# Last layers in other pieces: groups 0 to 7 in two chunks of four, the last chunk's pair features in two parts of 64 columns

### What does this kernel compute?

```python
e = jnp.stack([tbl_0[ids[:, 0]], ..., tbl_38[ids[:, 38]]], axis=1)      # 1024 x 39 x 32
conv1 = einsum('bid,bjd,ijk->bkd', e, e, W1.reshape(39, 39, 128))
hidden1, final1 = conv1[:, :64, :], conv1[:, 64:, :]
conv2 = einsum('bid,bjd,ijk->bkd', e, hidden1, W2.reshape(39, 64, 128))
z = jnp.sum(jnp.concatenate([final1, conv2], axis=1), axis=2)            # 1024 x 192
h = jnp.concatenate([z, dense_ctx], axis=1)                              # 1024 x 208
h = jnp.maximum(h @ W_top1 + b_top1, 0.0)                                # 512 wide
h = jnp.maximum(h @ W_top2 + b_top2, 0.0)                                # 256 wide
y = h @ W_top3
```

### Which lines change?

The chunks for pair features (`PAIRS`) and for the MLP (`TOPS`) become separate lists. Groups 0 to 7 form two chunks of four where they were one of eight; groups 8 to 15 keep one chunk, and its work is put behind groups 17 to 20 where it was behind 17 to 23; groups 16 to 27 stay as they were. The last four groups have one MLP still, but `conv2` and `final1` run twice, over 64 columns each, for groups 28 and 29 and for 30 and 31. The first of these is put in iteration 32 between the transposes of the hidden features of group 31 and that group's `gram`; on ScalarE its two copies stand between the copy of the transposed features and the copies to `pq` and `gq`. The two accumulation banks alternate by the running number of the accumulation. The sum of the two W1 halves for `final1` moves on VectorE from k=6 to k=2. The gathers have 128 indices each, as before.

```diff
-    CHUNKS = [(0, 8), (8, 16), (16, 24), (24, 28), (28, 32)]
-    NM = 2 + MC1 + MC2 + 1
+    NM = MC1 + MC2 + 1
+    def conv2_count(c):
+        return 2 * c + NM * sum(b <= PAIRS[c][0] for a, b in TOPS)
+    def mlp_count(c):
+        return 2 * sum(b <= TOPS[c][1] for a, b in PAIRS) + NM * c
...
-                if k == 6:
+                if k == 2:
                     dve.wait_ge(s_w1f, 32)
...
             for k in range(NK + 1):          # scalar engine
                 if k > 0:
                     copy_hidden(k - 1)
                     copy_hiddenT(k - 1)
                 if k < NK:
                     place_x(k)
+                else:
+                    behind(NK)
                 if k > 0:
                     copy_pg(k - 1)
-                behind(k)
+                if k < NK:
+                    behind(k)
             behind(NK + 1)
...
                 if k < NK:                   # tensor engine
                     transpose_x(k)
                     main(k, (3, 4))
+                else:
+                    behind(NK)
                 if k > 0:
                     gram(k - 1, 0)
                     gram(k - 1, 1)
...
-                behind(k)
+                if k < NK:
+                    behind(k)
             behind(NK + 1)
...
-CONV2_AT = [
-    [(9, 0, 5), (10, 5, 10), (11, 10, 15), (12, 15, 20)],
-    [(17, 0, 5), (18, 5, 10), (19, 10, 15), (20, 15, 20)],
-    [(25, 0, 10), (26, 10, 20)],
-    [(29, 0, 20)],
-    [(33, 0, 20)],
-]
-CONV2_ENDS = [12, 20, 26, 29, 33]
-FINAL1_AT = [13, 21, 27, 30, 33]
-MLP1_AT = [14, 22, 27, 30, 33]
-MLP2_AT = [15, 23, 28, 31, 33]
+PAIRS = [(0, 4), (4, 8), (8, 16), (16, 24), (24, 28), (28, 30), (30, 32)]
+TOPS = [(0, 4), (4, 8), (8, 16), (16, 24), (24, 28), (28, 32)]
+CONV2_AT = [[(5, 0, 20)], [(9, 0, 20)], [(17, 0, 10), (18, 10, 20)], [(25, 0, 10), (26, 10, 20)], [(29, 0, 20)], [(32, 0, 20)],
+            [(33, 0, 20)]]
+CONV2_ENDS = [at[-1][0] for at in CONV2_AT]
+FINAL1_AT = [6, 10, 19, 27, 30, 32, 33]
+MLP1_AT = [6, 10, 19, 27, 30, 33]
+MLP2_AT = [7, 11, 20, 28, 31, 33]
```

More of the change, by code:

```diff
@@ L138, in in_chunk, with in_top @@
         def in_chunk(c):
-            a, b = CHUNKS[c]
-            return (a % RING) * G, (b - a) * G
+            a, b = PAIRS[c]
+            top = max(a0 for a0, b0 in TOPS if a0 <= a)
+            return (a % RING) * G, (b - a) * G, a * G, (a - top) * G
+        def in_top(c):
+            a, b = TOPS[c]
+            return a * G, (b - a) * G
         def write_rows(engine, k):
@@ L187, in _ @@
                     write_rows(sp, 1)
-            sp.wait_ge(s_fc, NM * len(CHUNKS))
+            sp.wait_ge(s_fc, 2 * len(PAIRS) + NM * len(TOPS))
             sp.dma_start(out.rearrange("b o -> o b"), y_sb).then_inc(s_out, 16)
@@ L270, in copy_pg @@
                     if j == 0:
-                        for c, (a, b) in enumerate(CHUNKS):
+                        for c, (a, b) in enumerate(PAIRS):
                             if a <= k - RING < b:
-                                act.wait_ge(s_fin, NM * c + 2)
+                                act.wait_ge(s_fin, conv2_count(c) + 2)
                     src = bank_G[(NF * k + j) % 2][:, 0:(t1 - t0) * G4 * F].rearrange("p (s f) -> p f s", f=F)
@@ L280, in copy_pg, with finished @@
                     last.then_inc(s_pgc, 1)
-            def finished(c, n):
-                act.wait_ge(s_fin, NM * c + n + 1)
+            def finished(n):
+                act.wait_ge(s_fin, n + 1)
                 return bank_C[n % 2]
             def end_conv2(c):
-                at, n = in_chunk(c)
-                copy(c2_sb[:, 0:n], finished(c, 0)[0:K2, 0:n]).then_inc(s_fc, 1)
+                _, n, _, place = in_chunk(c)
+                copy(c2_sb[:, place:place + n], finished(conv2_count(c))[0:K2, 0:n]).then_inc(s_fc, 1)
             def end_final1(c):
-                at, n = in_chunk(c)
-                col = CHUNKS[c][0] * G
-                b = finished(c, 1)
+                _, n, col, _ = in_chunk(c)
+                b = finished(conv2_count(c) + 1)
                 copy(f1_sb[0:FIN1, col:col + n // 2], b[0:FIN1, 0:n // 2])
@@ L297, in end_mlp1 @@
             def end_mlp1(c):
-                at, n = in_chunk(c)
+                col, n = in_top(c)
                 if c == 0:
@@ L301, in end_mlp1 @@
                 for m in range(MC1):
-                    nc.scalar.activation(r1[:, m, 0:n], finished(c, 2 + m)[:, 0:n], ACT.Relu, bias=bt1_sb[:, m:m + 1]).then_inc(s_fc, 1)
+                    nc.scalar.activation(r1[:, m, 0:n], finished(mlp_count(c) + m)[:, 0:n], ACT.Relu, bias=bt1_sb[:, m:m + 1]).then_inc(s_fc, 1)
             def end_mlp2(c):
-                at, n = in_chunk(c)
-                col = CHUNKS[c][0] * G
+                col, n = in_top(c)
                 for m in range(MC2):
-                    nc.scalar.activation(r2[:, m, 0:n], finished(c, 2 + MC1 + m)[:, 0:n], ACT.Relu, bias=bt2_sb[:, m:m + 1]).then_inc(s_fc, 1)
-                copy(y_sb[:, col:col + n], finished(c, NM - 1)[0:1, 0:n]).then_inc(s_fc, 1)
+                    nc.scalar.activation(r2[:, m, 0:n], finished(mlp_count(c) + MC1 + m)[:, 0:n], ACT.Relu,
+                                         bias=bt2_sb[:, m:m + 1]).then_inc(s_fc, 1)
+                copy(y_sb[:, col:col + n], finished(mlp_count(c) + NM - 1)[0:1, 0:n]).then_inc(s_fc, 1)
             def behind(k):
-                for c, (a, b) in enumerate(CHUNKS):
+                for c, (a, b) in enumerate(PAIRS):
                     if k == CONV2_ENDS[c]:
@@ L316, in behind @@
                         end_final1(c)
[L317 to L320, removed]
+                    for t, (a0, b0) in enumerate(TOPS):
+                        if b0 == b and k == MLP1_AT[t]:
+                            end_mlp1(t)
+                        if b0 == b and k == MLP2_AT[t]:
+                            end_mlp2(t)
             for k in range(NK + 1):
@@ L374, in main, with copied @@
                     last.then_inc(s_main, 1)
+            def copied(n):
+                if n > 0:
+                    pe.wait_ge(s_fc, n)
             def conv2(c, fields):
-                at, n = in_chunk(c)
+                at, n, _, _ = in_chunk(c)
+                bank = bank_C[conv2_count(c) % 2]
                 if fields[0] == 0:
@@ L380, in conv2 @@
                         pe.wait_ge(s_w2, 16)
-                    else:
-                        pe.wait_ge(s_fc, NM * c)
-                    pe.wait_ge(s_pgc, NF * CHUNKS[c][1])
+                    copied(conv2_count(c) - 1)
+                    pe.wait_ge(s_pgc, NF * PAIRS[c][1])
                 for f in fields:
-                    last = matmul(bank_C[0][0:K2, 0:n], w2f[:, f, :], pq[:, f, at:at + n], f == 0, f == ILO - 1)
+                    last = matmul(bank[0:K2, 0:n], w2f[:, f, :], pq[:, f, at:at + n], f == 0, f == ILO - 1)
                 if fields[-1] == ILO - 1:
@@ L389, in final1 @@
             def final1(c):
-                at, n = in_chunk(c)
+                at, n, _, _ = in_chunk(c)
+                bank = bank_C[(conv2_count(c) + 1) % 2]
                 if c == 0:
                     pe.wait_ge(s_const, 2)
+                copied(conv2_count(c))
                 for f in range(THIRD):
                     for h in range(2):
-                        last = matmul(bank_C[1][64 * h:64 * h + FIN1, 0:n // 2], w1f[:, f, :],
+                        last = matmul(bank[64 * h:64 * h + FIN1, 0:n // 2], w1f[:, f, :],
                                       gq[:, f, at + h * n // 2:at + (h + 1) * n // 2], f == 0, f == THIRD - 1)
                 last.then_inc(s_fin, 1)
-            def copied(c, n):
-                pe.wait_ge(s_fc, NM * c + n)
             def mlp1(c):
-                at, n = in_chunk(c)
-                col = CHUNKS[c][0] * G
+                col, n = in_top(c)
                 if c == 0:
@@ L408, in mlp1 @@
                     cols = slice(m * P, (m + 1) * P)
-                    copied(c, max(2, 1 + m))
-                    matmul(bank_C[m % 2][:, 0:n], wt1c_sb[:, cols], c2_sb[:, 0:n], True, False)
-                    matmul(bank_C[m % 2][:, 0:n], wt1f_sb[:, cols], f1_sb[:, col:col + n], False, True).then_inc(s_fin, 1)
+                    bank = bank_C[(mlp_count(c) + m) % 2]
+                    copied(mlp_count(c) + max(0, m - 1))
+                    matmul(bank[:, 0:n], wt1c_sb[:, cols], c2_sb[:, 0:n], True, False)
+                    matmul(bank[:, 0:n], wt1f_sb[:, cols], f1_sb[:, col:col + n], False, True).then_inc(s_fin, 1)
             def mlp2(c):
-                at, n = in_chunk(c)
+                col, n = in_top(c)
+                second, third = mlp_count(c) + MC1, mlp_count(c) + MC1 + MC2
                 for m in range(MC2):
+                    bank = bank_C[(second + m) % 2]
                     for kc in range(MC1):
                         if m == 0:
-                            copied(c, max(3 + kc, 1 + MC1))
+                            copied(max(mlp_count(c) + kc + 1, second - 1))
```

(15 more changed lines are left out.)

### What did one profiled run look like?

The page is one execution under the profiler, slowest core; times in us unless marked ns, Lnnn a source line. Parts: engine busy times, 40 slices in busy tenths (PEclk is TensorE's granted clock), DMA queues, the critical chain, the costliest instruction groups (busy, mean ns, idle before and its releaser), DMA issues.

```text
span 497.3 us, 7057 instructions
## 1 busy us (share of the span) xinstructions
PE 420.2 (85%) x2304; PEld 220.9 (44%) x2304; DVE 292.0 (59%) x454; ACT 286.3 (58%) x915; POOL 314.5 (63%) x324
## 2 busy tenths in 40 slices
PE   0043578798778899899999999999999999999967
PEld 0001133343333255455554545555546555565556
DVE  3342537666677777667666767857666865756000
ACT  1002066658545577566776666677677664667742
POOL 4777777777777777777777777777777774000000
PEclk9998599979988899999999999999999999999979
DMA  8573778888788898888888888888788887760000
GB/s 241 116 201 85 189 205 249 218 230 239 208 211 233 225 257 225 229 233 241 226 223 244 227 238 246 242 229 238 230 241 225 256 230 216 243 221 3 0 1 0
DMA packets 43931, 99.64 MB, mean 200 GB/s; under 512 B 9803, under 2 KB 21973, under 8 KB 43766
## 3 DMA queue, kind: packets, MB, share of 16 engines
q1 hardware_dynamic: 32002, 90.37, 61.6%
q0 software_dynamic: 10240, 5.26, 8.3%
q10 hardware_dynamic: 1652, 3.56, 2.6%
HBM read 90.76 MB, written 8.39 MB: 199 GB/s over the span
## 4 chain that ended last, share of the span: by engine, by line
POOL 47%; PE 28%; issue 15%; DMA 4%; ACT 3%; SPq 1%; DVE 0%; ACTq 0%
POOL gath L160 47%; PE bank_H L336 12%; PE bank_C L336 10%; PE bank_G L336 5%; DMA xh<-xs_d 2%; DMA gath<-in_table,ids_sb 1%; PE bank_T L343 1%; ACT gq L235 1%; ACT pq L235 1%; SPq L182 1%; DMA base_sb<-in_base 1%; PE bank_X L351 1%; ACT xblk L235 0%; ACT top L235 0%; ACT hx L235 0%
## 5 line engine op out<-in xcount | busy, mean ns | idle before, releaser
L160 POOL DMA_INDIRECT gath<-in_table,ids_sb x320 | 314.3, 982 | 102.2 <-issue 97.2
L212 DVE TENSOR_TENSOR z<-op 117x512 f32<-117x512 f32 x448 | 281.7, 695 | 156.5 <-issue 102.1
L336 PE MATMUL bank_H<-z,w1s 117*64 117x512 f32 x896 | 230.4, 638 | 62.6 <-DVE z L212 62.1
L336 PEld LDWEIGHTS bank_H<-z,w1s 117*64 117x64 f32 x896 | 56.5, 141 | 166.2 <-issue 102.8
L336 PEld LDWEIGHTS bank_G<-xblk,hx 128*103 128x103 f32 x512 | 68.7, 171 | 51.8 <-issue 34.9
L235 ACT ACTIVATE hx<-bank_T 128x512 f32<-128x512 f32 x32 | 19.3, 602 | 118.1 <-PE bank_T L343 108.3
L336 PE MATMUL bank_G<-xblk,hx 128*103 128x156 f32 x512 | 85.2, 310 | 0.9 <-ACT hx L235 0.7
L235 ACT ACTIVATE gq<-bank_G 39x156 f32<-39x156 f32 (+5 forms) x288 | 80.3, 279 | 3.3
L235 ACT ACTIVATE xblk<-bank_X 32x156 f32<-32x156 f32 x256 | 74.3, 290 | 2.2
L235 ACT ACTIVATE pq<-bank_G 64x240 f32<-64x240 f32 (+1 forms) x192 | 64.5, 336 | 6.6 <-PE bank_G L336 2.5
L336 PE MATMUL bank_C<-pq,w2f 128*128 128x256 f32 (+1 forms) x200 | 38.5, 350 | 2.4 <-ACT gq L235 2.4
(11 more groups left out here) (19 smaller groups left out, 70.2 us busy)
## 6 DMA issues: line engine op xcount, KB each, us to landing
op<-xs_d SPq DMA_DIRECT2D x160, 468.0 KB
gath<-in_table,ids_sb POOLq DMA_INDIRECT x320
xh<-xs_d SPq DMA_DIRECT2D x32, 156.0 KB
xs_d<-gath SPq DMA_DIRECT2D x32, 140.0 KB
xs_d<-gath SPq DMA_DIRECT2D x32, 100.0 KB
w2f<-in_w ACTq DMA_DIRECT2D x1, 1280.0 KB, 8.9
wt_sb<-in_wt ACTq DMA_DIRECT2D x1, 512.0 KB, 11.5
xs_d<-gath SPq DMA_DIRECT2D x32, 15.0 KB
```

Source lines behind the costliest of these rows:

```text
L160: pool.indirect_dma_start(out=gath[:, k % NG, j, :], out_offset=None, in_=table, in_offset=bass.IndirectOffsetOnAxis(ap=ids_sb[:, k, j:j + ...
L212: nc.vector.tensor_tensor(z[:, n, cols], op[:, k % NO, a, cols], op[:, k % NO, b, cols], ALU.mult).then_inc(s_z, 1)
L336: return nc.tensor.matmul(dst, lhsT, rhs, start=first, stop=last)
```

### What were the times without the change?

| | |
|---|---|
| median of 3 runs | 501.45 us (500.46 to 501.55) |
| the profiled execution | 499.06 us, span 497.3 us |
| busy share of the span: TensorE, VectorE, ScalarE, GpSimd | 85%, 59%, 58%, 63% |
| chain of work that ended last, by engine | GpSimd 47%, TensorE 28%, issue 15%, DMA 4%, ScalarE 3% |
| TensorE busy and granted clock, 420 to 445 us | 24.96 of 25.00 us, 1.00 |
| TensorE busy and granted clock, 474.80 to 476.70 us | 1.88 of 1.90 us, 0.53 |
| TensorE busy and granted clock, 476.70 to 481.50 us | 2.29 of 4.80 us, 0.83 |
| TensorE busy and granted clock, 481.50 to 484.00 us | 2.45 of 2.50 us, 0.55 |
| TensorE busy and granted clock, 487.00 to 490.00 us | 2.54 of 3.00 us, 1.00 |

### What happened to the run time?

Run time went up by 1.9%.

The changed kernel takes 510.87 us (median of 4 runs, 509.4 to 512.11) against 501.5 us before: 1.0187 times the time before, 95% interval 1.0147 to 1.0227. It is slower by about 9.4 us, well outside the range of the prediction.

A forecast was written before the change was run, and what follows sets the result against it. Gathers pace the kernel up to 336.79 us, then TensorE's work sets the end. A gain of 0.5 to 0.7 us against a loss of about 1.3 us gave about +0.6 us: 502.1 us, range 499.8 to 504.2.

The forecast's parts named there:

- The gain ahead of the tail: MLP of groups 8 to 15 removed behind the last xh wait: of some 9 us only about 0.5 to 0.7 arrives.
- data for the groups behind it did hold TensorE back: TensorE can't run ahead of xh: at 12.5 us a group, group 25's xh is there at about 374.3 us.
- TensorE never idle from there to the last group: From the xh wait at 336.79 us until the last group, TensorE is never idle, so its work sets the end.
- the term for conv2 on 64 columns: At the end of the kernel, halved columns give an estimated 2.3 to 2.7 us for conv2, from 4.63 us at full clock.
- weight loads as the way to a slower end: If 64 columns leave conv2 bound by weight loads, it hardly shrinks: about 504 us; slower overall had chance 0.36.
- a low clock in both places: Both runs of conv2 and final1 at the end meet the low clock, each some 5 to 5.7 us.
- the end behind the gram: Behind the last gram, the end is 2.3 to 3.3 us shorter.
- a loss of about 1.3 us: Net at the kernel's end: the gram's release 3 to 4 us later against an end 2.3 to 3.3 us shorter.
- the first term: Last group: the added conv2 and final1 ahead of the gram make its release 3 to 4 us later.
- the second: Second term of the sum: the end behind the last gram gets 2.3 to 3.3 us shorter.

### Why was the prediction wrong?

Below, a pair is one run of conv2 (the second pair layer) and the final1 behind it; the early pair is the one that was added, for groups 28 and 29. The tail runs from the start of the last group's transposes of the hidden features to the end of the span.

**The gain ahead of the tail was forecast at 0.5 to 0.7 us, and nothing clear was measured.** The MLP of groups 8 to 15 did leave the stretch in which TensorE set the pace, and data for the groups behind it did hold TensorE back, as forecast; it now waits for xh as late as 405.36 us, where the last such wait before was at 336.79 us. (The forecast called TensorE never idle from there to the last group; four waits for ScalarE of 0.23 to 0.66 us stand there, and nothing hangs on them.) With the end of the kernel put back as it was, the new chunks of the first groups alone took 500.07 us, 0.9964 times before (0.9937 to 0.9991); of that gain, 1.07 us stand in the tail, where the gram ran at the higher clock. How much the chunks themselves brought is not settled, since the pace of the gathers varies by some 4 us from profile to profile. This half of the change has no part in the loss.

**The main cause: conv2 on half the columns does not get shorter, so the early pair is added work in the tail.** The step that failed is the term for conv2 on 64 columns, which the prediction put at 2.3 to 2.7 us by halving 4.63 us. It took 4.58 us at the full clock. An instruction of conv2 on 64 columns takes 113 ns, as on 128; with only 64 of the 128 weight columns, and all else equal, it took 59 ns. So in this kernel the load of 128 weight columns sets the pace from 128 moving columns down. The Trainium skill states in "TensorE: Matmul & The Clock Gate", section "LDWEIGHTS (loading the stationary operand)", that the time of a load goes by its columns, about P / 1.2 ns for P columns: an estimate of 107 ns for 128 columns and 53 ns for 64. At the full clock this case's traces agree for conv2, with 113 and 59 ns from instruction to instruction; at 0.50 of the clock conv2 took about 217 ns an instruction (8.70 us for 40, with the early pair one iteration sooner), and final1, whose loads have 64 columns in two halves, about 33 ns at the full clock, neither of which that figure gives.

The prediction had named weight loads as the way to a slower end, at about 504 us, but had not read it from the rows: conv2 of 256 columns took 4.48 us for 20 instructions, that of 128 columns 4.63 us for 40, and neither can show a floor below. With the clock held up, as told below, the kernel took 502.81 us, near that price; the rest of the 510.87 us it left out.

The early pair delays the gram by 6.64 - 1.35 = 5.29 us. Its place ahead of the gram is the smaller part of this: with the same pair moved behind the last gram, so that it runs while ScalarE copies, the last conv2 starts 10.88 us behind the transposes, against 12.58 us after the change and 7.29 us with the end put back. So 1.70 us go by the place, and 3.59 us of the pair stay on the path there too. That order took 500.89 us in place of 510.87 us mainly because it leaves no idle time ahead of the last conv2 and the clock stayed up: from the start of the last conv2 to the end it took 13.98 us in place of 19.54 us.

**The second cause: the clock behind the wait.** The prediction reckoned with a low clock in both places and put each pair at 5 to 5.7 us, so that the end behind the gram would be 2.3 to 3.3 us shorter. The early pair ran at 1.00 throughout; that its 6.15 us come near the 5.7 us is luck, as a low clock that was not there made up for a conv2 that did not shrink. The last pair took 7.26 and 2.99 us, since TensorE was at 0.50 of its clock (1.2 GHz) for 13.6 us, into the MLP, where it had been there for 3.4 us before. From the gram on, the end is 25.48 us where it was 22.48 us, 3.00 us longer. With ten matmuls that nobody reads put into the 2.39 us wait ahead of the last conv2, the clock stayed at 1.00, the tail was 5.60 us shorter and the kernel took 502.81 us; with the last pair widened to 128 columns it stayed at 1.00 as well, and the kernel took 505.58 us.

**The sum.** Forecast were a gram 3 to 4 us later and an end 2.3 to 3.3 us shorter, from which the prediction took a loss of about 1.3 us (the middles of the two ranges give 0.7 us). Measured were a gram 5.29 us later and an end 3.00 us longer, together 8.29 us of the 9.4 us. The mechanism of the first term was right, its size was not; the second had the wrong sign. By cause, the 8.29 us can be estimated from the runs. With the end put back the tail is 22.76 us, of which 6.09 - 4.70 = 1.39 us are a conv2 at the low clock, so 21.37 us without it. The tail of 26.52 us with the wait filled, at the full clock, is 5.15 us longer: that is the early pair. The low clock cost 5.60 us after the change and, by the same estimate, 23.83 - 21.37 = 2.46 us before: 3.14 us more.

**What stays open.** Why the clock, once down, stayed down for 13.6 us and in the kernel with the early pair one iteration sooner for over 22 us, under a TensorE that was busy nearly all the time, and for 3.4 us where conv2 had 128 moving columns or 64 weight columns, is not shown. Shown is what stood there: in both long stretches the matmuls behind the wait were those of 64 columns that wait for 128-column weight loads. Nor is it shown what decides whether the clock falls: behind the same 2.39 us wait it fell with 128 columns in one kernel (the end put back) and not in another (the last pair widened). Each kernel was profiled in one execution, so chance in the moment of the fall is not excluded there; the four times of the changed kernel, 509.4 to 512.11 us, and the ten with the wait filled, 501.19 to 507.7 us, do not overlap.

### What carries over to other kernels?

Before a matmul is cut into pieces with fewer moving columns, set those columns against the columns of its weights: in fp32 here, from 128 moving columns down to 64, time went by the 128 weight columns, and two halves cost two wholes. Work that is split off to be done early pays only where its engine would wait: ahead of the instruction that releases another engine the early pair cost 5.29 us, and behind it, where it filled a wait of 2.39 us, still 3.59 us. At the end of a kernel, where TensorE waits for copies, read the granted clock of each stretch before and after the wait: here the low clock cost the changed kernel 5.60 us, about as much as the added work.

### What did the runs show of the hardware that was not expected?

- An fp32 matmul on 64 moving columns lasts as long as one on 128 when it loads 128 weight columns: 113 ns an instruction; with 64 weight columns 59 ns. final1, with 64 weight columns in two halves, took 1.74 us for 52 instructions at 64 columns and 1.71 us at 32.
- Behind the same 2.39 us wait the granted clock fell to 0.50 for 13.6 us with conv2 on 64 columns, and for 3.4 us or not at all, in two kernels, with conv2 on 128 columns. Widening the last pair to twice the columns made the kernel 5.3 us faster.
- Useless matmuls in a wait paid: 20 instructions, 2.39 us of work, kept the clock at 1.00, and the median fell from 510.87 to 502.81 us, of which 5.60 us show in the tail.
